# Fused transformer block: GELU evaluated twice on ScalarE, remainders taken by VectorE from PSUM, and the turn of a batch reordered

## The edit

- After each half tile of fc1, ScalarE evaluates GELU twice: once into u_hi, rounded, and once in full in place in PSUM. VectorE takes the remainder u_lo from PSUM. Before, ScalarE wrote u once to SBUF, VectorE rounded it and GpSimd took the remainder. For the last half tile of a step, VectorE rounds and subtracts between the first score tiles.
- fc1 uses four half tiles of PSUM in turn where it used two, and the projection four where it used two. The fc2 of the last four groups uses another PSUM tile than their fc1.
- ScalarE rounds the weights of fc1 (after the last exponentials of a step) and those of fc2, and those of V during fc1; VectorE rounds those of Q and K among the transposed tiles. Before, VectorE rounded all of fc1's, half of fc2's and all of Q's, K's and V's.
- In the turn, VectorE alternates additions and statistics, the odd tiles' remainders move from GpSimd to VectorE, the second half of K and half of the transposes come later, and the 2 MB of x for the batch are loaded behind the weights of fc2 instead of ahead of them. One mask row is computed and copied to the other heads by DMA.
- The statistics of a batch's first layer norm are taken a few steps earlier.

```diff
--- before.py
+++ after.py
...
-FC2_CHUNK_AT = {0: 2, 2: 3}
-FC2_ON_DVE = 2
-QKV_SPLIT_AFTER = 2
+FC2_CHUNK_AT = {1: 2, 3: 3}
+FC2_CHUNK_AT_TURN = {1: 0, 2: 1, 3: 2, 4: 3}
+V_SPLIT_AFTER = 3
+NORM1_BESIDE = {0: (0, 1, 2, 3), 1: (), 2: (4,), 3: (5, 6), 4: (7,), 5: (), 6: (), 7: ()}
+EVEN1_AFTER = {0: 0, 1: 2, 3: 4, 4: 6}
+ODD1_AFTER = {0: 1, 1: 3, 3: 5, 5: 7}
...
-            return pair[Q_PAIR][:, (tt % 2) * N:(tt % 2 + 1) * N]
+            return pair[(Q_PAIR, V_PAIR)[tt // 2 % 2]][:, (tt % 2) * N:(tt % 2 + 1) * N]
...
-        def u_full(i):
-            return (u_01, u_23)[i % 4 // 2][:, i % 2, :]
+        def fc1_place(i):
+            of = (pair[Q_PAIR], tail)[i % 4 // 2]
+            return of[:, (i % 2) * N:(i % 2 + 1) * N]
...
-                    sp.dma_start(attn_acc[:, :, :], row_block(x, b)).then_inc(acc_loaded, 16)
                 load_wproj(n, g)
-                load_fc2(m, g)
...
                 load_gate(b)
                 if ln2 is not None:
...
+                    sp.wait_ge(mask_rows, 2 * (b + 1))
+                    for st in (k_st, q_st):
+                        sp.dma_start(st[MASK_ROW:MASK_ROW + 1, 1:HG, :].bitcast(F32),
+                                     st[MASK_ROW:MASK_ROW + 1, 0:1, :].broadcast_to((1, HG - 1, S)).bitcast(F32)).then_inc(mask_spread, 16)
+                load_fc2(m, g)
+                if ln2 is not None:
+                    sp.wait_ge(x1_stored, 16 * b)
+                    sp.dma_start(attn_acc[:, :, :], row_block(x, b)).then_inc(acc_loaded, 16)
...
+            def qk_weights_low(n):
+                pool.wait_ge(qk_w_hi_ready, n + 1)
+                qkv_low(0)
+                qkv_low(1).then_inc(qk_w_ready, 1)
+            def v_weights_low(n):
+                pool.wait_ge(v_w_hi_ready, n + 1)
+                qkv_low(2).then_inc(v_w_ready, 1)
...
                 act.wait_ge(w_ready, 2 * JT * m + JT)
+                nc.scalar.activation(table_warm[:, :], eps_col[:, 0:1], ACT.Sqrt)
...
                     for t in range(TT)[token_tiles(part)]:
                         nc.scalar.activation(x_next[:, t, :], attn_acc[:, t, :], ACT.Identity, bias=shift[:, t:t + 1],
                                              scale=rstd[:, t:t + 1]).then_inc(norm_ready[1], 1)
+                    if part == 0:
+                        even_high(1, b, (0, 2))
...
-            def gelus(m, n, src, ln1=None, mask_b=None, fc2_after=None):
+            def gelus(m, alone=False, more=False, n=None, ln1=None, mask_b=None):
                 for i in range(JT * HALVES):
-                    j = i % JT
+                    j, half = i % JT, i // JT
                     act.wait_ge(fc1_full, JT * HALVES * m + i + 1)
...
+                    src = fc1_place(i)
+                    bias = w_in[:, FC1_W + j:FC1_W + j + 1]
+                    if alone or i < JT * HALVES - 1:
+                        nc.scalar.activation(u_hi[j][:, half * N:(half + 1) * N], src, ACT.Gelu_apprx_tanh, bias=bias)
+                    nc.scalar.activation(src, src, ACT.Gelu_apprx_tanh, bias=bias).then_inc(u_hi_ready, 1)
+                    if ln1 is not None and i in EVEN1_AFTER:
+                        even_high(0, ln1, (EVEN1_AFTER[i],))
+                    if more and i == V_SPLIT_AFTER:
+                        v_weights_high(n + 1)
+                    c = i - (1 if alone else JT + 1)
+                    if 0 <= c < (JT if alone else 2 if mask_b is None else 0):
+                        fc2_high(m, c, alone)
+                    if mask_b is not None and i == 0:
+                        mask_rows_of_head(mask_b, 0)
...
+            def v_weights_high(n):
+                act.wait_ge(wqkv_loaded, 16 * (n + 1))
+                nc.scalar.activation(qkv_hi[:, 2 * N:3 * N], qkv_in[:, 2 * N:3 * N], ACT.Copy).then_inc(v_w_hi_ready, 1)
...
+            def fc1_high(m):
+                act.wait_ge(raw_loaded, 16 * (m + 1))
+                for c in range(JT):
+                    cols = slice(c * N, (c + 1) * N)
+                    nc.scalar.activation(w_hi[:, cols], w_in[:, cols], ACT.Copy).then_inc(w_hi_ready, 1)
...
+                if m is not None or n == G - 1:
+                    act.wait_ge(attn_ready, HALVES * (n + 1))
+                    fc1_high(m + 1 if m is not None else 0)
             loops(act, step)
...
+            def add_and_variance2(n, b, part):
+                ts = list(range(TT)[token_tiles(part)])
+                if part == 0:
+                    add_projection(ts[:1], n, b, True)
+                for i, t in enumerate(ts):
+                    add_projection(ts[i + 1:i + 2], n, b, True)
+                    dve.wait_ge(proj_added, TT * n + t + 1)
...
             def odd_high(which, b, tiles):
+                def full(t):
+                    src, o = norm_place(which, t)
+                    return src[:, o:o + N].rearrange("p (k c) -> p k c", c=P)
...
                 for t in tiles:
                     dve.wait_ge(norm_t[which], TT * b + t + 1)
                     norm_evacuate(False, which, b, t)
+                for t in tiles:
                     dve.wait_ge(odd_out[which], TT // 2 * b + t // 2 + 1)
...
+                    nc.vector.tensor_copy(highs[which][:, :, t * P:(t + 1) * P], full(t)).then_inc(odd_split[which], 1)
+                for t in tiles:
+                    cols = slice(t * P, (t + 1) * P)
+                    dve.wait_ge(odd_split[which], TT // 2 * b + t // 2 + 1)
+                    nc.vector.tensor_tensor(lows[which][:, :, cols], full(t), highs[which][:, :, cols].bitcast(F32),
+                                            ALU.subtract).then_inc(odd_low[which], 1)
...
+            def qk_weights_high(n):
                 dve.wait_ge(wqkv_loaded, 16 * n + 16)
...
+                nc.vector.tensor_scalar(qkv_in[:, 0:N], qkv_in[:, 0:N], SCALE, None, ALU.mult)
+                nc.vector.tensor_scalar(qkv_in[:, QKV_W:QKV_W + 1], qkv_in[:, QKV_W:QKV_W + 1], SCALE, None, ALU.mult).then_inc(wq_scaled, 1)
+                nc.vector.tensor_copy(qkv_hi[:, N:2 * N], qkv_in[:, N:2 * N])
+                dve.wait_ge(wq_scaled, n + 1)
+                nc.vector.tensor_copy(qkv_hi[:, 0:N], qkv_in[:, 0:N]).then_inc(qk_w_hi_ready, 1)
...
+            def u_last_high(m):
+                i = JT * HALVES - 1
+                dve.wait_ge(u_hi_ready, JT * HALVES * (m + 1))
+                nc.vector.tensor_copy(u_hi[JT - 1][:, N:2 * N], fc1_place(i)).then_inc(u_last_hi, 1)
...
+            def u_last_low(m):
+                i = JT * HALVES - 1
+                dve.wait_ge(u_last_hi, m + 1)
+                nc.vector.tensor_tensor(u_lo[JT - 1][:, N:2 * N], fc1_place(i), u_hi[JT - 1][:, N:2 * N].bitcast(F32),
+                                        ALU.subtract).then_inc(u_ready, 1)
...
+            def u_low(m, alone=False, ln1=None):
+                for i in range(JT * HALVES if alone else JT * HALVES - 1):
                     j, half = i % JT, i // JT
-                    dve.wait_ge(gelu_ready, JT * HALVES * m + i + 1)
-                    nc.vector.tensor_copy(u_hi[:, j, half * N:(half + 1) * N], u_full(i)).then_inc(u_hi_ready, 1)
...
+                    nc.vector.tensor_tensor(u_lo[j][:, cols], fc1_place(i), u_hi[j][:, cols].bitcast(F32),
+                                            ALU.subtract).then_inc(u_ready, 1)
+                    if ln1 is not None and i in ODD1_AFTER:
+                        odd_high(0, ln1, (ODD1_AFTER[i],))
...
                     if ln1 is not None:
-                        variance1(ln1)
                         pick_mod(0, ln1)
-                    mask_q_or_k(n, 1)
+                    if ln2 is not None:
+                        odd_h2(ln2, (1, 3))
+                        scale_and_shift2(ln2, 1)
+                    mask_half(n, 1, 0, pair[K_PAIR][:, 0:N])
+                    if ln2 is None:
+                        mask_half(n, 1, 1, pair[K_PAIR][:, N:2 * N])
...
-                        odd_h2(ln2)
+                        mask_half(n, 1, 1, pair[K_PAIR][:, N:2 * N])
+                        odd_h2(ln2, (5, 7))
...
                 for t in range(TILES):
+                    if m is not None and t == 1:
+                        u_last_high(m)
+                    if m is not None and t == 2:
+                        u_last_low(m)
                     filled(t)
...
+                elif m is not None and more:
+                    qk_weights_high(n + 1)
+                if known(n, 0) or ln2 is not None and not known(b, B - 1):
+                    variance1(b + 1)
...
                     nc.vector.tensor_tensor(attn_ch[:, cols], tail[:, cols], den_bc[:, cols], ALU.mult).then_inc(attn_ready, 1)
-                if m is not None or n == G - 1:
-                    dve.wait_ge(attn_ready, HALVES * (n + 1))
-                    fc1_high(m + 1 if m is not None else 0)
...
-            def fc1(m, i, out=tail, h2_lo_at=None):
+            def fc1(m, i, h2_lo_at=None):
                 j, half = i % JT, i // JT
-                if i >= 2:
```

(108 more changed lines are left out.)

317 lines of the change are left out of this document (127 added, 190 removed).

## The program it belongs to

```python
mod = silu(c) @ ada_w.T + ada_b
shift_msa, scale_msa, gate_msa, shift_mlp, scale_mlp, gate_mlp = jnp.split(mod, 6, axis=1)
h = layernorm(x) * (1 + scale_msa) + shift_msa
x = x + gate_msa * attention(h, padding_mask)       # 16 heads, masked softmax, qkv_w, proj_w
h = layernorm(x) * (1 + scale_mlp) + shift_mlp
h = gelu(h @ fc1_w.T + fc1_b, approximate=True) @ fc2_w.T + fc2_b
x = x + gate_mlp * h
```

## Where the time went without the edit

| | |
|---|---|
| median of 3 runs | 2267.12 us (2258.41 to 2267.54) |
| profiled execution | 2264.56 us, span 2262.8 us |
| TensorE matmul busy | 2084.2 us (92%) |
| VectorE busy | 1322.6 us (58%) |
| ScalarE busy | 1411.3 us (62%) |
| GpSimd busy | 678.7 us (30%) |
| chain that ended last, by engine | PE 65%; DVE 17%; ACT 9%; issue 5%; DMA 2%; POOL 1%; SPq 1% |

### Profiler output for the unedited kernel

The page is one execution under the profiler, slowest core; times in us unless marked ns, Lnnn a source line. Parts: engine busy times, 40 slices in busy tenths (PEclk is TensorE's granted clock), DMA queues, the critical chain, the costliest instruction groups (busy, mean ns, idle before and its releaser), DMA issues.

```text
span 2262.8 us, 25892 instructions
## 1 busy us (share of the span) xinstructions
PE 2084.2 (92%) x9184; PEld 1347.1 (60%) x9184; DVE 1322.6 (58%) x1795; ACT 1411.3 (62%) x2024; POOL 678.7 (30%) x497
## 2 busy tenths in 40 slices
PE   6798987989999998999999999998999999997998
PEld 5435545466665746657475665746657474655777
DVE  5747739375473838658374665937738383645344
ACT  3588887678384765767658384766848566484111
POOL 2301100170312315335040502346223130434443
PEclk9889998999999999999999999999999999998999
DMA  4803110351302014062130303235030220412111
GB/s 156 225 16 81 33 51 1 83 160 57 89 30 69 29 34 128 28 156 88 57 98 20 98 20 77 65 95 177 20 78 21 58 59 20 126 64 55 57 37 56
DMA packets 65079, 162.45 MB, mean 72 GB/s; under 512 B 9395, under 2 KB 11971, under 8 KB 62163
## 3 DMA queue, kind: packets, MB, share of 16 engines
q1 hardware_dynamic: 64982, 161.18, 25.3%
HBM read 94.99 MB, written 14.70 MB: 48 GB/s over the span
## 4 chain that ended last, share of the span: by engine, by line
PE 65%; DVE 17%; ACT 9%; issue 5%; DMA 2%; POOL 1%; SPq 1%; DVEq 0%; ACTq 0%
PE tail L1402 12%; PE tail L1549 11%; PE pair L1628 11%; PE tail L1357 10%; DVE neg_max L1247 7%; PE pair L1614 7%; PE pair L1382 4%; PE pair L1357 4%; ACT pair L936 3%; ACT probs L950 3%; PE pair L1425 2%; DVE attn_acc L1142 2%; DVE w_hi L1109 1%; PE tail L1382 1%; DMA w_in<-in_wfc 1%
## 5 line engine op out<-in xcount | busy, mean ns | idle before, releaser
L936 ACT ACTIVATE pair<-pair,neg_max 128x1024 f32<-128x1024 f32 x512 | 557.3, 1089 | 151.2 <-DVE neg_max L1247 147.5
L1247 DVE TENSOR_REDUCE neg_max<-pair 128x1 f32<-128x1024 f32 x512 | 606.8, 1218 | 47.4 <-PE pair L1614 44.4
L950 ACT ACTIVATE probs<-pair 128x1024 f32<-128x1024 f32 x512 | 493.7, 1022 | 90.2 <-PE pair L1628 48.2
L648 POOL TENSOR_TENSOR w_lo<-w_in,w_hi 128x512 fp32r<-128x512 f32 x128 | 171.3, 1361 | 826.1 <-DVE w_hi L1109 812.6
L1614 PE MATMUL pair<-k_st,q_st 97*128 97x512 f32 x896 | 304.1, 423 | 50.1 <-ACT pair L936 29.6
L1628 PE MATMUL pair<-q_st,k_st 99*128 99x512 f32 x896 | 295.2, 451 | 14.5 <-ACT probs L950 13.4
L1628 PEld LDWEIGHTS pair<-q_st,k_st 99*128 99x128 f32 x896 | 159.0, 201 | 214.0 <-ACT probs L950 146.9
L1549 PE MATMUL tail<-probs,v_tok 128*32 128x512 f32 x2048 | 278.9, 623 | 2.3 <-ACT probs L950 2.3
L1614 PEld LDWEIGHTS pair<-k_st,q_st 97*128 97x128 f32 x896 | 168.7, 198 | 120.9 <-ACT pair L936 66.2
L660 POOL TENSOR_TENSOR u_lo<-u,u_hi 128x512 fp32r<-128x512 f32 x128 | 178.1, 1410 | 196.6 <-DVE u_hi L1125 196.6
L1283 DVE TENSOR_TENSOR attn_ch<-tail,den_bc 128x512 f32<-128x512 f32 x32 | 22.1, 692 | 360.4 <-PE tail L1549 359.8
(11 more groups left out here) (136 smaller groups left out, 3085.0 us busy)
## 6 DMA issues: line engine op xcount, KB each, us to landing
w_in<-in_wfc SPq DMA_DIRECT2D x16, 1026.0 KB, 5.1
w_in<-in_wfc SPq DMA_DIRECT2D x64, 256.0 KB, 3.0
q_st<-q_hi SPq DMA_DIRECT2D x112, 128.0 KB, 2.3
k_st<-k_hi SPq DMA_DIRECT2D x112, 128.0 KB, 2.4
qkv_in<-in_wqkv SPq DMA_DIRECT2D x16, 769.5 KB, 4.6
x_next<-in_x SPq DMA_DIRECT2D x4, 2048.0 KB, 11.6
attn_acc<-in_x SPq DMA_DIRECT2D x4, 2048.0 KB, 10.4
mlp_acc<-in_fc_b SPq DMA_DIRECT2D x4, 2048.0 KB, 15.9
```

The source lines that it names most:

```text
L648: nc.gpsimd.tensor_tensor(lo[:, cols], raw[:, cols], hi[:, cols].bitcast(F32), ALU.subtract).then_inc(w_ready, 1)
L936: nc.scalar.activation(dst[:, :], dst[:, :], ACT.Exp, bias=neg_max[:, t:t + 1], accum_out=den[:, t:t + 1]).then_inc(exp_done, 1)
L950: nc.scalar.activation(probs[:, (kt % 2) * HG + h, :], place(units, "key", j)[:, :], ACT.Exp).then_inc(exp_done, 1)
L1247: nc.vector.tensor_reduce(neg_max[:, t:t + 1], place(units, "score", t)[:, :], AX_X, ALU.max, negate=True).then_inc(neg_max_ready, 1)
```

## Forecast, written ahead of the run

The prediction took TensorE to bound ordinary steps and to wait elsewhere. Gains of 4 us (ordinary steps), 21 (turns), 5 (final turn), 6 (last steps) and 7 (MLPs alone) sum to 43, taking 2267 to 2224 us, range 2195 to 2258.

## Measured

Faster: a run takes 3.3% less time than it did.

The changed kernel takes 2188.53 us (median of 4 runs, 2184.28 to 2193.22), beside 2264.84 us for the kernel before: a ratio of 0.967, 95% interval 0.964 to 0.970. It is 76 us faster.

The account below looks back on a forecast made before the run.

Parts of the forecast that it names:

- the second GELU: Ordinary step: eight more evaluations at 690 ns, 5.5 us, hidden because TensorE bounds and ScalarE has room.
- the last step of a batch: TensorE idles 4.6 of 48 us there; moved statistics give back 3 us in each of two, 6 us.
- The final turn: TensorE idles 13.5 of 26 us and keeps most of it, as the norm stays serial; gain 5 us.
- The turns: VectorE's rounding before projections, GpSimd's norm remainders and fc2's late weights removed: 7 us each, 21 in three.
- The MLPs alone: VectorE's rounding ahead of its additions and the wait between fc1 and fc2 nearly all go: 7 us in four groups.
- The ordinary steps: TensorE bounds; the projection's four PSUM buffers give 0.7 us a step, 4 us in six.
- The feared delay: Where scores start, fuller ScalarE and VectorE delay twelve steps by 5 us each, 60 in all: 2284 us; slower had chance 0.08.

## Review

### Why the prediction was right in its direction and too small

**The main cause.** In the kernel before, VectorE held TensorE up in two places: ahead of fc1 it had early work to do, and beside fc1 GpSimd slowed it. The two together are worth 46 us, beside the 76 that the change gave, and each was shown by itself. With GpSimd's remainders of GELU's result cut to 8 of 512 columns, and likewise those of the first norm's even tiles, the kernel took 2238.4 us, 23.8 less than before. With fc1's weight rounding given to ScalarE and the first norm's statistics taken earlier it took 2239.4 us, 23.3 less. With both it took 2216.5 us, 46.2 less. The changed kernel takes 2188.5. The 46 us are what the two are worth in the kernel before and not an exact share of the 76, since the change leaves the even tiles' remainders on GpSimd and gives VectorE the subtraction of u. In the traces, both together took 29.9 us from the two last steps of a batch, where the change took 31.8, and 18.6 from the three turns, where it took 22.3. From the last batch's last step to the end they took 5.4 us of the 20.4: there the rest of the change gives most.

**GELU twice is not what pays.** The changed kernel with one GELU per half tile, and VectorE rounding from PSUM, took 2188.0 us, as fast as with two. What counts, by these runs, is that GpSimd no longer works on u beside VectorE, which instead subtracts it from PSUM in time. The prediction took the second GELU for hidden, and that was right; it is seven more in a step and not eight, since the last half tile is left to VectorE.

**The step that failed: the last step of a batch.** The prediction gave back 3 us in each of two, 6 in all, from 4.6 us of idle TensorE in a window of 48 us, and named only the moved statistics. The traces show 14.9 and 16.9 us, 31.8 in all. Three things were mis-sized.

- The window was cut too early. It ended at 883 us, and the step's first row maximum, with which its scores start on VectorE, came at 892.5. Between 876 and 890 us TensorE was busy 8.4 of 14 us, and half of that stretch lies outside the window. A stretch has to be cut at events, here the first matmul of fc1 and the first maximum, not at round times.
- The idle time was explained by the statistics alone. They stand ahead of fc1: with fc1's rounding and the statistics moved away from there, and nothing else changed, the front of the step, from its start to the first matmul of fc1, fell from 27.2 to 21.3 us. But as much again was lost behind it, in the stretch from that matmul to the first row maximum, which kept its 34.8 us in that run. In the kernel before, the chain that ended last runs there through VectorE, instruction after instruction, as these of its lines show (start us, us):

```profile
879.44 1.44 DVE u_hi L1125
880.88 1.43 DVE w_hi L1119
882.31 1.46 DVE u_hi L1125
```

  Those instructions were slow because GpSimd worked beside them. VectorE's 52 instructions of the stretch took 29.96 us with GpSimd at work and 20.99 us with most of its work gone, and the stretch fell from 34.8 to 28.8 us. A cast of 512 columns took 0.41 us alone and 1.52 us beside a subtraction of GpSimd, and the profile counts all of it as busy time. The Trainium skill, page SBUF — State Buffer, section SBUF: two separate sides, says that VectorE and GpSimd share one pair of SBUF ports, which one instruction holds until it ends, so that the other engine waits. The trace agrees with that rule by these two times. The change brings the stretch to 26.6 us; the last 2.2 us were not isolated, and the four half tiles of PSUM for fc1, where there were two, may be their cause.
- Idle time of TensorE was taken for the bound of the gain. From the start of a last step to its first row maximum TensorE idled 10.1 us, but this part of the step shrank by 14.9 us: the busy time fell as well, from 51.8 to 47.1 us, for nearly as many matmuls (226 and 223 records). The granted clock there was 0.94 before and 1.00 after, so part of the matmuls before ran below the upper level of 2.4 GHz.

**The final turn.** 5 us were forecast, 9.9 came. The reason given, that the norm stays serial, is still true in the trace of the changed kernel (TensorE is busy 10.2 of 17 us there), but fc1 now starts 17.3 us after the last weighted sum instead of 27.2. Handing over fc1's rounding with the earlier statistics, alone in the kernel before, brought these 27.2 us to 23.9; how the rest divides over the interleaved additions and the halves of the norm was not tried.

**The turns: right size, partly by luck.** 7 us for each turn were forecast, 21 in all, and 22.3 came. The forecast named VectorE's rounding ahead of the projections, GpSimd's remainders of the norm and the late weights of fc2. Taking the rounding away shortened the front of a turn by only 2.1 us of the 6.0 that the change gives; taking GpSimd's u away, which the forecast did not name, shortened the stretch from fc1 to the first row maximum by 3.5 to 4.0 us, where the change itself takes 4.1 us from one turn and 1.5 from each of the other two. The other 3.9 us of the front were not isolated; the order of the work and of the loads is what the change has left for them.

**The MLPs alone: right.** 7 us were forecast from the 1.9 us of idle TensorE in 46 us, and 7.6 came. The chain of waits in one of them before, and then after, shows how:

```profile
2143.40 11.25 PE tail L1402 x48
...
2155.28 3.63 DVE w_hi L1109 x4
2158.92 1.18 DVE fc_bias L1112
2160.09 0.60 DVE mlp_acc L1147
...
2160.74 5.77 PE tail L1402 x24
```

```profile
2070.91 21.99 PE pair L1431 x96
```

In the kernel before, fc2's matmuls stood until VectorE had rounded the next weights and made its addition; in the kernel after they run without a break.

**The ordinary steps: nothing.** 4 us were forecast for the projection's four PSUM buffers, 0.2 came. The front of a step did fall, from 21.4 to 20.5 us, and the stretch of fc1 by 1.2 us, but from the first row maximum to the next step it went from 81.0 to 83.0 us on average. VectorE's split of the last half tile moved from before the first maximum to behind it, which may have shifted that mark; no run tried it. TensorE is busy 39.00 of 39 us in the first part of such a step, so that it bounds there, as the prediction said, and the 0.9 us that each front gave did not reach the end of the step.

**The feared delay.** The way to 2284 us was that ScalarE and VectorE would hold up the first scores. They are as full there as before, 9.58 and 9.27 of 10 us, but no step is longer by the feared 5 us: the most that one of the six ordinary steps grew is 2.1 us, and the six together are 0.2 us shorter.

**Undoing and doing alone differ.** With the rounding and the statistics put back into the changed kernel it took 2195.9 us, 7 us more; the same part taken out of the kernel before was worth 23 us. The changed kernel has slack at that place which the kernel before lacked: in the front of a last step VectorE is busy 10.2 of 20.5 us there, and was busy 19.8 of 27.2.

### What to carry to other kernels

An engine that is off the critical path can still set its length: where VectorE's copies of one shape from SBUF vary by a factor of three, look for GpSimd beside them, and take GpSimd's work out of that stretch. Leaving an operand in PSUM spares that instruction the wait, but done alone, for the first norm's odd tiles in the kernel before, it made the kernel no faster (2263.8 us). Cut a stretch at the events that bound it before its idle time goes into a sum. And measure what a part is worth by doing it alone in the old kernel as well as by undoing it in the new one.

### What the runs showed of the hardware

In the kernel before, each of the 117 rounding copies of 128x512 from SBUF to SBUF that VectorE ran with GpSimd idle took 0.41 to 0.43 us. The 187 that overlapped an instruction of GpSimd took 1.26 us in the median and up to 2.46. The order of starting decided: the 43 that started ahead of GpSimd's instruction took no longer than those alone, and the 131 that took longer had all started behind it, of which 126 ended 0.28 to 0.29 us after it. In the changed kernel VectorE's 44 rounding copies from PSUM took 0.68 to 0.69 us, whether GpSimd worked beside them (26) or not (18). The Trainium skill, page VectorE: DVE Perf Modes, section Why PSUM operands drop a tier, explains the slower pace from PSUM by VectorE's single read port there, where SBUF gives it two. The trace agrees with 0.69 against 0.43 us. Here the slower source was the faster one, since it does not wait: beside GpSimd, 0.69 us stand against 1.26 in the median. A subtraction of two SBUF operands in the fc1 stretch of a last step, 0.69 us on average with most of GpSimd's work gone, took 1.42 us on average beside it.
